# The mLSTM part of a hybrid block: eight steps and four closing steps written out one by one, with another order on every engine

### Which function is being tuned?

```python
# 1. mLSTM block on the group-normed x.  Wq, Wk, Wv: block diagonal, 4x4 blocks; 8 heads of 32
x_m, z = split(gn(x) @ W_up.T)                     # 256 + 256 channels
x_act  = silu(conv_b + sum(shift(x_m, 3 - k) * conv_w[:, 0, k] for k in range(4)))
q, k, v = x_act @ Wq, x_act @ Wk, x_m @ Wv
ig, fg = concat(q, k, v) @ W_i.T + b_i, concat(q, k, v) @ W_f.T + b_f
lf   = log_sigmoid(fg);  lc = cumsum(lf)           # over the tokens
logD = where(causal, lc_i - lc_j + ig_j, -inf);  m = max_j logD;  D = exp(logD - m)
Cmat = (qh @ kh.T / sqrt(32)) * D
h    = Cmat / (max(|sum_j Cmat|, exp(-m)) + 1e-6) @ vh
hn   = (h - mean(h)) / sqrt(var(h) + 1e-5) * norm_w      # per token and head, over its 32 channels
x    = x + (((hn + skip * x_act) * silu(z)) @ W_down.T)
# 2. attention over the BATCH axis (4 entries), for each of the 1024 positions
H = ln(x);  e = tanh(H @ fc_w.T + fc_b) @ score_w
x = x + (running softmax over the batch entries s <= t of e[s], times H[s])
# 3. mixture of experts on ln(x): 8 experts, the 2 best of each token
w, idx = top2(softmax(ln(x) @ Wr + br)), w /= sum(w)
x = x + sum_k w_k * (gelu((ln(ln(x)) * ln_g[e] + ln_b[e]) @ W1[e] + b1[e]) @ W2[e] + b2[e])
```

### Which lines change?

All steps are written out: t runs over 0 to 11 in plain Python on every engine, so that the register arithmetic and the branches are gone and every wait is on a constant. What a step t does is spread differently: heads of t; norm, gate and down projection of t-1; attention turn and fc of t-2; score, softmax, mix, routing rows and logits of t-3; routing and scatters of t-4. The four values 8 to 11 of t are the drain. Next to that:

- **Order.** State, keys, values, gates and queries of t+1 stand between the heads of t. The gate chain of t+1 takes three slots of VectorE (behind weigh 5, behind the residual, behind weigh 7). Head 0 of t+1 is issued before values 7 of t. The x_m product is made for t+3, and stands with z's product and fc as five dense 512-column products behind the last head. The convolution is two steps ahead.
- **Folds.** Wq and Wk are folded into one matrix, so the scores take x_act as their keys and the transposed k is gone. The head mean is folded into the value weights (`centre`), so `mu` and `dd` are gone. x_m's gate part is 16 more columns of the v product (144 columns), and the gates' turn adds the two parts (4 products). The norm's eps is carried in a square of the norm (`nsq`), with no reciprocal. The bf16 split takes the upper halves of fp32 words in place, with no CAST; the spread product is one bf16 pass over 96 rows.
- **To ScalarE.** The rows hnm, xt and xrow (4 instructions each) and the two squares. Table loads in a step: two, one of them ahead of its use (`preload`).
- **GpSimd.** No squares; the 8 scatters are split 4 and 4; three more table entries and 4 more selects in the prologue.
- **Other.** More tiles have two copies. The state goes through ring banks. `expert_out` is laid out by token, so that the final loads move 4096 bytes per partition in one piece and not 8 pieces of 512.

```diff
             def qkv(t, b):
-                    mm(bank[:, P:INNER + 16], xact[:, 1, b, :], kg[:, 1, :], start=False, stop=False, ...)
-                    mm(bank[:, P:P + 16], xmb[0], mg[:, 0, :], start=False, stop=False, ...)
-                    mm(bank[:, P:P + 16], xmb[1], mg[:, 1, :], start=False, stop=True, ...)
-                    for f in range(HALVES):
-                        last = mm(bank[:, P * f:P * f + P], xmb[f], bd[:, 2, f, :], start=True, stop=True)
+                mm(bank[:, P:INNER + 16], xact[:, 1, b, :], kg[:, 1, :], start=False, stop=True, ...)
+                mm(bank[:, 0:P + 16], xmb[0], vg[:, 0, :], start=True, stop=False, ...)
+                mm(bank[:, P:INNER + 16], xmb[1], vg[:, 1, :], start=False, stop=True, ...)
...
-                for w, names in ((0, ("q0", "q1")), (1, ("kT0", "kT1"))):
...
+                    for b in range(B):
+                        last = mm(bank[:, P * b:P * b + P], spread[:, f, b].rearrange(...), uparts, ...)
...
-                v.reciprocal(rr[:, f], nrm[:, f]).then_inc(sem("norm_chain"), 1)
-                v.tensor_tensor(dd[:, f]..., num..., bc(mu[:, f]..., 2, DH), ALU.subtract)
+                v.tensor_scalar(nrm[:, f], nrm[:, f], ROW_EPS, (DH * LN_EPS) ** 0.5, ALU.add, ALU.mult)
+                v.tensor_tensor(nsq[:, f], nrm[:, f], nrm[:, f], ALU.mult)
...
-            between(pe, step)
+                    head(t, 7)
+                    values(t, 6)
+                if three:
+                    rows_turn(t - 3)
+                if nxt:
+                    gate_cols(t + 1)
+                    head(t + 1, 0)
+                if now:
+                    values(t, 7)
+                if nxt:
+                    gate_turn(t + 1)
+                if t + 3 < T:
+                    up(t + 3, 0, ("xm0", "xm1"))
+                if now:
+                    up(t, 2, ("z0", "z1"))
+                if two:
+                    attn_fc(t - 2)
+                if three:
+                    logits(t - 3)
+            for t in range(T + 4):
+                step(t)
...
-                sp.dma_start(ya[t], y2.rearrange("(kb t p) c -> t p kb c", kb=2 * B, p=P)[t]
+                sp.dma_start(ya[t], y2.rearrange("(t p kb) c -> t p kb c", kb=2 * B, p=P)[t]
...
+            chain(g.memset(centre[:, :], -1.0 / DH))
```

More of the change, by code:

```diff
@@ L70 @@
 class Ring:
[L77 to L83, removed]
-    def __init__(self, prologue):
[L86 to L95, removed]
@@ L228, in block_kernel @@
         rs1 = sb("rs1", [P, B])
-        hnm = sb("hnm", [P, B, C])
+        nb1 = sb("nb1", [P, B])
+        nb3 = sb("nb3", [P, B])
+        hnm2 = [sb(f"hnm{i}", [P, B, C]) for i in range(2)]
         hnmT = sb("hnmT", [C, B, P])
@@ new lines, in step @@
+                one, two, three, four = 0 <= t - 1 < T, 0 <= t - 2 < T, 0 <= t - 3 < T, 0 <= t - 4 < T
+                if now:
+                    weigh(t, 0)
+                if t == 0:
+                    conv(1, 0)
+                    halo(2, 0)
+                if four:
+                    route_logits(t - 4)
+                if three:
+                    softmax_in(t - 3)
+                if two:
+                    attn_bias(t - 2)
+                if one:
+                    norm_a(t - 1, 1)
+                    norm_b(t - 1, 1)
+                    norm2(t - 1, 0)
@@ new lines, in step @@
+                if one:
+                    norm2(t - 1, 1)
+                if three:
+                    mix(t - 3)
+                if now:
+                    weigh(t, 3)
+                if four:
+                    places(t - 4)
+                if one:
+                    gated(t - 1, 0)
+                if three:
+                    mix_stats(t - 3)
+                if four:
+                    places_out(t - 4)
+                if now:
+                    weigh(t, 4)
+                if one:
+                    gated(t - 1, 1)
@@ L1464, in _ @@
+                if now:
+                    weigh(t, 7)
+                if nxt:
+                    qprime(t + 1)
+                if one:
+                    residual_stats(t - 1)
+                if now:
+                    norm_a(t, 0)
+                    norm_b(t, 0)
+            for t in range(T + 4):
+                step(t)
+            taken(dve, T - 1, "count")
             chain(v.tensor_copy(tailrow[:, :], offs[0:1, :]))
```

1130 lines of the change are left out of this document (595 added, 535 removed), and 5 rows, old and new, of the table STEP.

### What does the profiler show before the change?

One profiled execution on the slowest core, in us unless ns is written; L12 is line 12 of the kernel. 1 busy time (PEld: TensorE's weight loads), 2 busy tenths in 40 slices (PEclk: granted clock), 3 DMA queues, 4 the chain that ended last, 5 costly groups with the idle time before them and its releaser, 6 DMA issues.

```text
span 842.2 us, 14529 instructions
## 1 busy us (share of the span) xinstructions
PE 676.9 (80%) x3912; PEld 528.3 (63%) x3913; DVE 523.7 (62%) x1635; ACT 303.4 (36%) x743; POOL 285.4 (34%) x282
## 2 busy tenths in 40 slices
PE   6579979969888996998899699799341399999960
PEld 4456757847665774766577476567231299999950
DVE  6432356787557748756784774755756477676645
ACT  3352252542253144225314422612100155555530
POOL 6010113326033432613343251342405244454440
PEclk9577598988686867868687795959655599999985
DMA  7500000000000000000000000000000212222219
GB/s 190 162 1 1 1 0 1 1 2 25 0 0 6 19 0 0 25 0 0 6 19 0 0 25 0 0 16 11 0 0 32 74 57 65 65 61 65 65 45 282
DMA packets 41723, 27.86 MB, mean 33 GB/s; under 512 B 6823, under 2 KB 38457, under 8 KB 41696
## 3 DMA queue, kind: packets, MB, share of 16 engines
q1 hardware_dynamic: 31456, 16.45, 7.5%
q0 software_dynamic: 4352, 8.47, 2.8%
q10 hardware_dynamic: 5888, 2.62, 1.1%
HBM read 16.36 MB, written 11.67 MB: 33 GB/s over the span
## 4 chain that ended last, share of the span: by engine, by line
PE 54%; DVE 23%; issue 9%; DMA 5%; POOL 3%; ACT 2%; SPq 2%; DVEq 1%; POOLq 0%
PE pS L789 9%; PE pO L806 7%; PE pG L729 6%; PE pO L999 5%; DVE cacc L1110 4%; PE pS L986 3%; PE pA L986 3%; PE pA L782 2%; PE pA L783 2%; PE pA L784 2%; DVE x_tok L1289 2%; POOL expert_rows L1652 2%; PE pO L798 2%; DVE KV L1174 1%; DVE nrm L1188 1%
## 5 line engine op out<-in xcount | busy, mean ns | idle before, releaser
L789 PEld LDWEIGHTS pS<-qT,kT 32*128 32x128 f32 x512 | 81.1, 237 | 38.6 <-issue 37.8
L1166 DVE TENSOR_TENSOR PT<-pS,D 128x512 f32<-128x512 f32 x64 | 43.7, 689 | 85.6 <-PE pS L789 75.7
L789 PE MATMUL pS<-qT,kT 32*128 32x128 f32 x512 | 95.8, 340 | 0.0
L806 PEld LDWEIGHTS pO<-vext,PT 128*128 128x128 f32 x512 | 78.1, 231 | 20.0 <-issue 9.3
L1644 POOL TENSOR_TENSOR var<-var,mhalf 128x16 f32<-128x16 f32 x16 | 46.5, 2903 | 124.8 <-DVE var L1208 124.8
L806 PE MATMUL pO<-vext,PT 128*128 128x33 f32 x512 | 81.0, 309 | 7.4 <-DVE PT L1166 7.4
L1652 POOL DMA_INDIRECT expert_rows<-xrow,slot x64 | 65.0, 1016 | 45.2 <-DVE slot L1385 23.6
L549 ACT ACTIVATE D<-pA 128x512 f32<-128x512 f32 x64 | 38.1, 596 | 88.8 <-PE pA L784 87.5
L729 PE MATMUL pG<-xT,wupT 128*128 (+1 forms) x64 | 55.7, 1022 | 0.1
L1110 DVE SCALAR_TENSOR_TENSOR cacc<-xm,convw,cacc 128x512 f32<-128x512 f32 x48 | 51.2, 1068 | 6.1 <-ACT cacc L473 4.9
L649 ACT ACTIVATE sx<-pS,b1f 128x128 f32<-128x128 f32 x144 | 41.2, 369 | 30.6 <-PE pS L986 29.9
(11 more groups left out here) (324 smaller groups left out, 1506.2 us busy)
## 6 DMA issues: line engine op xcount, KB each, us to landing
vs<-expert_rows SPq DMA_DIRECT2D x36, 65.0 KB
vext<-expert_rows SPq DMA_DIRECT2D x36, 65.0 KB, 1.8
x_tok<-in_x SPq DMA_DIRECT2D x8, 256.0 KB, 6.1
w<-in_L_ffn_W SPq DMA_DIRECT2D x1, 2048.0 KB, 10.1
w<-in_L_ffn_W SPq DMA_DIRECT2D x8, 256.0 KB, 7.0
xT<-expert_out SPq DMA_DIRECT2D x4, 512.0 KB, 6.3
out<-x_tok ACTq DMA_DIRECT2D x8, 256.0 KB, 6.2
expert_rows<-xrow,slot POOLq DMA_INDIRECT x64, 2.3
```

The source lines that it names most:

```text
L789: last = mm(pS[h % 2][:, P * b:P * b + P], kT[q:q + DH, f, b, :], qT[q:q + DH, f, b, :], start=True, stop=True)
L806: last = mm(pO[b // 2][:, o:o + DE], PT[:, h % 2, b, :], vext[:, b, h, :], start=False, stop=(h % HPH == HPH - 1), skip_group_check=True)
L1166: v.tensor_tensor(PT[:, h % 2].rearrange("p b i -> p (b i)"), pS[h % 2][:, :], D[:, h % 2].rearrange("p b i -> p (b i)"), ALU.mult).then_i ...
```

### What were the times without the change?

| | us |
|---|---|
| runs shown | 839.23, 839.6, 841.62 |
| median | 839.6 |
| the profiled execution | 844.02 |
| its span in the trace | 842.2 |

### Did it help?

The kernel now needs 12.4% less time.

The changed kernel takes **736.1 us** in the median of four runs (732.6 to 740.5), against 839.7 for the kernel before (839.2 to 841.6): a ratio of 0.8765, with a 95% interval of 0.8711 to 0.882. The forecast was 748, with a range of 700 to 812. The profiled execution took 734.2 us, with a span of 732.4.

A forecast was written before the change was run, and what follows sets the result against it. TensorE bounds a step, but below its peak clock. From the span of 842.2: prologue -2, steps -110, drain +24, experts 0, final sums -4, giving 750.2; the median lies 2.6 lower, so 748 us, range 700 to 812.

The forecast's parts named there:

- The sum: Whole kernel: span 842.2 - 2 - 110 + 24 + 0 - 4 = 750.2, median 748 us.
- TensorE's work: In a step: 6.7 us of TensorE's work removed, so 48 to 50 becomes about 43 us at the full clock.
- The waits: In a step: TensorE's waits stay at 8.4 us, so 43 of work gives 51.4 before the clock's loss.
- walk of VectorE's queue: In a step: the new order walked, 41 to 42 of work, some 8 waits, 2 collisions: 51 to 52 us.
- The clock: In middle steps: low clock in the sparse part adds 4 us, giving 56 each for t = 3 to 6.
- My reason for the clock: In middle steps: only 4 us lost, half a low stretch's cost, because dense products stand in one piece right ahead.
- (a): Rival, steps: clock falls in each sparse stretch, returns only with dense products; middle step 62, median 798 us; chance 0.24.
- (c): Rival, steps: high clock holds all along, steps at VectorE's pace, 387 us together; median 703 us; chance 0.18.
- (d): Rival, step's end: chains stay in the way, only TensorE's removed 6.7 us won; steps 64 to 66, median 824; chance 0.10.
- (b): Rival, steps: low clock holds through the heads, 85 us a step, slower, median near 970 us; chance 0.06.
- Drain and end: Drain: longer lag leaves four steps' routing open, +24 us. Final sums: larger load packets, -4 us.

The follow-up runs named there:

- the padded kernel: The changed kernel with each head's 32 query rows copied by ScalarE into a 128-row tile, zero elsewhere, and one qT kept for two: 672.1 us, ratio 0.8014.
- the late gate chain: The changed kernel with scores over 128 rows, and the gate chain of t+1 in one piece behind weigh 7: 718.1 us, ratio 0.8544, against 673.0 without the move.

### Why was the prediction right, and where not?

- **The sum.** Forecast 748, measured 736; by stage 60, 420, 98, 152, 20 against 58.6, 406.8, 96.1, 150.8, 20.1 (the stages' cuts differ by up to 2.6 us from those of the prediction). The sign, the size and the places were right. Span against span the miss is larger, 750.2 against 732.4: I took 2.6 us off the span to get the median, and the measured median lies 3.7 above the profiled span.
- **TensorE's work.** Forecast 43 us a step at the full clock. The step of 251 to 303.7 has 48.65 busy at 0.92, so 52.68 x 0.08 = 4.2 of it is the low clock's, and 44.4 is work; the step before it gives 45.61 - 1.9 = 43.7. Right. The worth of the folds was 4.7 us of time a step (5.6 of busy time) where I had 6.7. Its rows were from a step that was partly at the low clock, and I may have taken off too little for it; no run parts this from the rest.
- **The waits: the step that failed.** I carried "waits as before, 8.4" over into the new step, and backed it with a walk of VectorE's queue that ended at the same 51 to 52. Measured, TensorE idles 3.1 us in a middle step. VectorE does wait for logits and score, as the walk had it (6.8 and 2.5 us in the step of 251.1), but TensorE hardly waits for VectorE in turn (7.4 us in all eight steps), because with the gate chain in its slots nothing at the step's end hangs on it. I had added VectorE's waits and work into a period as if the two queues had to meet once a step. That made a middle step 5 us too long. A part of the waits is hidden by the low clock and not gone: with scores over 128 rows TensorE idles 32.4 us in the steps, or 4.1 in each.
- **The clock: mis-sized the other way.** I added 4 us to the middle steps. By their clock the eight steps lost 0.17 x 406.8 = 69 us, or 8.6 each: little in most, 19 in the one at 0.71 (64.22 x 0.29), 18 in the first, and 19 in the last (49.21 x 0.38), which I had at 40 us in all and which took 51.7. From head 0 to head 0 the steps took 49.5, 46.2, 45.1, 49.0, 51.3, 64.6, 49.3 and 51.7 us, against 55, 50, 51, four of 56, and 40. Six were 34 us shorter together than I had them, two were 20 longer. That these errors of opposite sign left a total only 13 us off is luck.
- **My reason for the clock.** I said that the dense products in one piece would hold it up. The runs show otherwise: cut in two they do as well, and filling the rows of the score products does what the one piece was meant to do. The prediction saw that the clock fell with TensorE fully busy and drew nothing from it, though the 32-row scores took half of these 4 us or more:

```profile
292.18 2.07 PE L789 MATMUL pS<-qT,kT 32*128 32x128 f32 x8
```

- **The rivals.** (a), the clock falling in each step, came in three of eight steps, and not quite as told: at 345 the clock came back among heads, and in the first step it was 0.50 from 109 to 115, with the dense products begun at 112.3. (c), a high clock all along, is what the padded kernel does, at 672 us, below the 703 that I gave it: its steps take 341.6 us where I had 387, by the pace of VectorE, which is busy for 255 of them. (d), the chain staying exposed, didn't come; what it would cost is what the late gate chain shows, 5.5 us a step. (b) didn't come, though one step, at 64 us, was near the 67 from which it decides.
- **ScalarE.** A scaled row took 0.48 us there, not the 0.3 that I assumed. It was hidden in the steps.
- **Drain and end.** Forecast +24 and -4, measured +19.9 and -3.7. The last scatter's start came 78.7 us behind the last values; I had 81.5.

### What carries over to other kernels?

When TensorE's clock falls while it is busy, look at how many rows its products fill there, and not only for gaps: filling a thin product up with zero rows cost some copies on an idle engine and gave 64 us of 736. Build a period from the bounding engine's queue alone, and count another engine's wait only where the bounding one waits for it. Before parts of a change are priced one by one, find what makes the runs scatter and fix that first; at a steady clock, differences of 6 us could be told that had been lost in a spread of 30.

### What was not expected of the hardware?

- A product of 32 rows takes TensorE as long as one of 128 of the same columns (a median of 0.27 us each with 32 rows, 0.28 with 128), but the steps are granted less clock with it: 0.83 with 32 rows, 0.86 with 64, 0.96 with 128, and 0.99 with 32 and 96 of zeros.
- The same code in the steps took 407 us in one run and 439 in another, by the clock alone.
- VectorE's one product in the gate chain (L1213, 0.27 us in most steps) took 3.27 us where GpSimd ran a power and the masked state, 289.3 to 293.0:

```profile
289.84 3.27 DVE L1213 TENSOR_TENSOR fmin<-lc,g 32x128 f32<-32x128 f32 x1
```

```profile
290.57 2.40 POOL L1737 TENSOR_TENSOR KVm<-KV,headmask 128x1056 f32<-128x1056 f32 x1
```

That is the collision which the prediction took from the convolution's taps. By the Trainium skill ("SBUF — State Buffer", Who interferes with whom), a VectorE instruction with two inputs in SBUF contends with a GpSimd instruction that reads SBUF. The trace agrees: L1213 reads lc and g, both GpSimd instructions read SBUF too, and 3.27 us went by in place of 0.27.
